# An attention, cross-attention and FFN layer: x quantised inside the cross-attention, FFN weights transposed in its last pass, h kept in PSUM

## The edit

The x of the FFN is quantised in the cross-attention steps, 512 tokens at a time, out of the residual tile `res` that the layer norm wrote, and stored in a tensor of its own (`xq_d`). The FFN slots load it ready. The FFN weights are scaled and rounded in earlier steps, and are transposed in 9 fills among the groups of step 15 (the first three in step 14's last groups). The loop over steps has one step more, and the slots -2 to 3 of the FFN stand among the groups of steps 14 to 18. In a slot h stays in PSUM, where `silu * up` writes it over `up` and from where the block maximum and the normalisation read it. The add of the rounding goes from VectorE to GpSimd, and a tile leaves the pipeline one slot earlier. On TensorE the transpose of h comes after the down projection. The order of the attention's work within its groups changes too on every engine.

```diff
-        ps_h = psum[:, 4:6, :].rearrange("p b n -> p (b n)")
-        ps_x, ps_y = psum[:, 6, :], psum[:, 7, :]
+        ps_x, ps_y = psum[:, 4, :], psum[:, 7, :]
+        ps_h = psum[:, 5:7, :].rearrange("p b n -> p (b n)")
...
+        def ffn_slots(eng, slot, first, before_loop=lambda: None):
+            for n in range(first, 8):
+                one_slot(slot, n)
+            before_loop()
             with eng.Fori(0, (NT - 10) // 2) as it:
                 for j in range(2):
                     slot(it * 2 + (8 + j), j, lambda m: True, lambda m: it + (8 + j + m) // 2)
-            for n in range(NT - 2, NT + 6):
-                peeled(n)
+            for n in range(NT - 2, NT + 4):
+                one_slot(slot, n)
...
+            def transpose_weight(s, f):
+                if s != NS - 1:
+                    return
+                pe.wait_ge(wq_pool, 4 * 3)
+                if f < 2:
+                    pe.wait_ge(A.row_max.sem, A.row_max.at(2 * rows_before(NS)))
+                else:
...
             def slot(n, par, has, half):
-                if has(-4):
-                    pe.wait_ge(F.hq.sem, F.hq.value(n - 4, 1))
-                    if has(-5):
-                        pe.wait_ge(F.h_lo.sem, F.h_lo.value(n - 5, 1))
-                    for a in range(FFT):
-                        cols = P if a < FFT - 1 else FFR
-                        last = nc.tensor.transpose(ps_h[0:cols, a * P:(a + 1) * P],
-                                                   hq[par][:, a * P:a * P + cols], ident[:, :])
-                    last.then_inc(F.ht_ps.sem, 1)
                 if has(0):
+                    if not has(-1):
...
                     pe.wait_ge(F.fx_hi.sem, F.fx_hi.value(n, 1))
                     pe.wait_ge(F.fx_lo.sem, F.fx_lo.value(n, 1))
-                    for i, (bank, used, done) in enumerate(((ps_g, F.silu, F.g_ps), (ps_u, F.h, F.u_ps))):
-                        if has(-1):
-                            pe.wait_ge(used.sem, used.value(n - 1, 1))
+                    for i, (bank, done) in enumerate(((ps_g, F.g_ps), (ps_u, F.u_ps))):
+                        if has(-1) and i == 0:
+                            pe.wait_ge(F.silu.sem, F.silu.value(n - 1, 1))
+                        if has(-1) and i == 1:
+                            pe.wait_ge(F.h_steps.sem, F.h_steps.value(n - 1, 4))
...
                 if has(1):
-                    pe.wait_ge(F.xq.sem, F.xq.value(n + 1, 1))
...
+                    pe.wait_ge(F.xq_in[1 - par].sem, F.xq_in[1 - par].value(half(1), 1))
...
-                if has(-4):
-                    pe.wait_ge(F.h_hi.sem, F.h_hi.value(n - 4, 1))
-                    pe.wait_ge(F.h_lo.sem, F.h_lo.value(n - 4, 1))
...
+                if has(-3):
+                    pe.wait_ge(F.h_hi.sem, F.h_hi.value(n - 3, 1))
+                    pe.wait_ge(F.h_lo.sem, F.h_lo.value(n - 3, 1))
...
                     tiles = [(a, P if a < FFT - 1 else FFR) for a in range(FFT)]
                     split_matmul(ps_y[:, 0:HID], [(hT_hi[0:r, a, :], hT_lo[0:r, a, :]) for a, r in tiles],
                                  [(wdT[0][0:r, a, :], wdT[1][0:r, a, :]) for a, r in tiles],
                                  True, True).then_inc(F.y_ps.sem, 1)
...
+                if has(-2):
...
+                    pe.wait_ge(F.hq.sem, F.hq.value(n - 2, 3))
+                    if has(-3):
+                        pe.wait_ge(F.h_lo.sem, F.h_lo.value(n - 3, 1))
+                    for a in range(FFT):
+                        cols = P if a < FFT - 1 else FFR
+                        last = nc.tensor.transpose(ps_h[0:cols, a * P:(a + 1) * P],
+                                                   hq[par][:, a * P:a * P + cols], ident[:, :])
+                    last.then_inc(F.ht_ps.sem, 1)
...
+                    if g == 0:
+                        weigh(s - 1, 2)
+                        cross_tail(s, g)
+                        first_tiles(s, 0)
...
+                        transpose_weight(s, 3)
...
+                        transpose_weight(s + 1, 0)
+                    if g == 6:
...
+                        transpose_weight(s + 1, 1)
...
+                        first_tiles(s - 1, 1)
+                    if g == 7:
...
+                        transpose_weight(s + 1, 2)
...
+                        first_tiles(s - 1, 2)
...
+                        first_tiles(s + 1, -1)
...
+            def quant_magic(s):
...
+                c = s - NS // 2
+                magic = x_magic[:, :, :]
+                act.wait_ge(A.x_norm.sem, A.x_norm.at(c + 1))
+                nc.scalar.activation(magic, x_norm[:, :, :], ACT.Abs).then_inc(A.x_magic.sem, 1)
+                act.wait_ge(A.x_magic.sem, A.x_magic.at(3 * c + 1))
+                nc.scalar.activation(magic, magic, ACT.Relu, bias=m_low[:, :], scale=MAGIC).then_inc(A.x_magic.sem, 1)
+                act.wait_ge(A.x_magic.sem, A.x_magic.at(3 * c + 2))
+                nc.scalar.activation(magic, magic, ACT.Identity, bias=m_back[:, :], scale=1.0
+                                     ).then_inc(A.x_magic.sem, 1)
...
+            def quant_scale(s):
...
+                c = s - NS // 2
+                dve.wait_ge(A.y.sem, A.y.at(s + 1))
+                nc.vector.tensor_reduce(amax_x[:, :, :, 0], res[s % 2].rearrange("p t (b n) -> p t b n", n=BLK), X,
+                                        ALU.max, apply_absolute_value=True).then_inc(A.x_scale.sem, 1)
...
+                    dve.wait_ge(A.x_round.sem, A.x_round.at(3 * c))
+                nc.vector.tensor_scalar(scale_x[:, :, :, :], amax_x[:, :, :, :], 1.0 / 6.0, 1e-12,
+                                        ALU.mult, ALU.max).then_inc(A.x_scale.sem, 1)
+                dve.wait_ge(A.x_scale.sem, A.x_scale.at(3 * c + 2))
+                nc.vector.reciprocal(rec_x[:, :, :, :], scale_x[:, :, :, :]).then_inc(A.x_scale.sem, 1)
...
             def slot(n, par, has, half):
...
+                h = ps_u[:, :, 0:HALF]
                 if has(-1):
-                    dve.wait_ge(F.silu.sem, F.silu.value(n - 1, 1))
-                    dve.wait_ge(F.u_ps.sem, F.u_ps.value(n - 1, 1))
-                    if has(-2):
-                        dve.wait_ge(F.h_steps.sem, F.h_steps.value(n - 2, 4))
-                    nc.vector.tensor_tensor(h_f[:, :].rearrange("p (b n) -> p b n", b=2), ps_u[:, :, 0:HALF],
-                                            sg[:, :].rearrange("p (b n) -> p b n", b=2), ALU.mult
-                                            ).then_inc(F.h.sem, 1)
-                if has(-4):
-                    dve.wait_ge(F.h_hi.sem, F.h_hi.value(n - 4, 1))
+                    dve.wait_ge(F.h_steps.sem, F.h_steps.value(n - 1, 3))
+                    if has(-3):
+                        dve.wait_ge(F.hq.sem, F.hq.value(n - 3, 1))
...
+                    nc.vector.tensor_tensor(
+                        halves(xn_h[1 - par]).rearrange("p b (c n) -> p b c n", n=BLK),
+                        h.rearrange("p b (c n) -> p b c n", n=BLK),
+                        rec_h[:, :, :].rearrange("p (b c) o -> p b c o", b=2).to_broadcast([P, 2, HB // 2, BLK]),
+                        ALU.mult).then_inc(F.h_steps.sem, 1)
+                if has(-3):
...
                     nc.vector.tensor_tensor(hT_lo[:, :, :], ps_h[:, 0:FFT * P].rearrange("p (a n) -> p a n", n=P),
                                             hT_hi[:, :, :], ALU.subtract).then_inc(F.h_lo.sem, 1)
-                if has(2):
-                    dve.wait_ge(F.xf_in[par].sem, F.xf_in[par].value(half(2), 1))
...
-                    block_max(xf[par][:, :].rearrange("p (b n) -> p b n", n=BLK), F.x_steps, amax_x)
-                if has(-5):
...
+                if has(-4):
...
-                if has(-2):
-                    dve.wait_ge(F.h_magic.sem, F.h_magic.value(n - 2, 3))
...
-                    nc.vector.tensor_tensor(sum_h[par][:, :], xn_h[par][:, :], magic_h[par][:, :], ALU.add
-                                            ).then_inc(F.h_sum.sem, 1)
...
-                if has(-1):
-                    dve.wait_ge(F.h.sem, F.h.value(n - 1, 1))
...
-                    block_max(h_f[:, :].rearrange("p (b n) -> p b n", n=BLK), F.h_steps, amax_h)
+                if has(0):
+                    dve.wait_ge(F.silu.sem, F.silu.value(n, 1))
+                    dve.wait_ge(F.u_ps.sem, F.u_ps.value(n, 1))
+                    nc.vector.tensor_tensor(h, h, halves(sg[:, :]), ALU.mult).then_inc(F.h.sem, 1)
+                    dve.wait_ge(F.h.sem, F.h.value(n, 1))
...
+                    nc.vector.tensor_reduce(amax_h[:, :, :].rearrange("p (b c) o -> p b (c o)", b=2),
+                                            h.rearrange("p b (c n) -> p b c n", n=BLK), X, ALU.max,
+                                            apply_absolute_value=True).then_inc(F.h_steps.sem, 1)
                 if has(1):
...
-                if has(-1):
...
-                    block_scale(n - 1, F.h_steps, amax_h, scale_h[1 - par])
-                if has(-1):
```

(120 more changed lines are left out.)

859 lines of the change are left out of this document (450 added, 409 removed).

## The computation

```python
def fp4_quant_dequant(x):                      # BLOCK = 16
    xb = x.reshape(shape[:-1] + (shape[-1] // BLOCK, BLOCK))
    scale = jnp.maximum(jnp.max(jnp.abs(xb), axis=-1, keepdims=True) / 6.0, 1e-12)
    idx = jnp.searchsorted(_MID, jnp.abs(xb / scale))
    return (_GRID[idx] * jnp.sign(xb / scale) * scale).reshape(shape)

def fp4_linear(x, w):
    return jnp.einsum('bsk,nk->bsn', fp4_quant_dequant(x), fp4_quant_dequant(w))

x = _layernorm(x + self_attention(x))          # 4 x 1024 x 256, 16 heads of 16, causal
x = _layernorm(x + cross_attention(x, ctx))    # 154 context tokens a batch
h = jax.nn.silu(fp4_linear(x, w_gate)) * fp4_linear(x, w_up)      # 704 wide
x = _layernorm(x + fp4_linear(h, w_down))
```

## Where the time went without the edit

| | |
|---|---|
| time, median of 3 | 835.47 us (832.94 to 835.7) |
| the profiled execution's own time | 837.4 us |
| its span | 835.7 us |
| granted TensorE clock, mean | 0.928 |
| busy: TensorE matmul (PE) | 708.1 us, 85% |
| busy: VectorE (DVE) | 639.9 us, 77% |
| busy: ScalarE (ACT) | 528.2 us, 63% |
| busy: GpSimd (POOL) | 410.2 us, 49% |

### One profiled run, no edit

How to read it: one execution, slowest core, us unless ns; L and a number is a source line. 1 busy time by engine, 2 the same in 40 slices (tenths; PEclk the granted TensorE clock), 3 DMA queues, 4 the chain that set the end, 5 groups by cost and what they waited for, 6 DMA issues and landing times.

```text
span 835.7 us, 17393 instructions
## 1 busy us (share of the span) xinstructions
PE 708.1 (85%) x5948; PEld 404.5 (48%) x5948; DVE 639.9 (77%) x1350; ACT 528.2 (63%) x837; POOL 410.2 (49%) x490
## 2 busy tenths in 40 slices
PE   4368899899999899999999987567888888888865
PEld 2124456556555554444444333334565565555543
DVE  3266588868878888988977643438999999999982
ACT  3015577667778757665766474447777877778651
POOL 5502244334434411043052014148999999999942
PEclk9659899989999999999999799679999999999976
DMA  3635446746564556454623111110111111111110
GB/s 106 119 66 117 131 91 122 201 95 131 115 151 111 102 108 146 114 107 94 154 67 72 37 53 51 64 32 20 44 53 50 44 50 52 48 50 44 44 33 31
DMA packets 79437, 69.43 MB, mean 83 GB/s; under 512 B 13193, under 2 KB 78729, under 8 KB 79244
## 3 DMA queue, kind: packets, MB, share of 16 engines
q1 hardware_dynamic: 79372, 68.57, 35.0%
HBM read 45.26 MB, written 22.65 MB: 81 GB/s over the span
## 4 chain that ended last, share of the span: by engine, by line
POOL 18%; PE 17%; issue 9%; DVE 6%; ACT 3%; POOLq 0%; DVEq 0%; ACTq 0%
POOL area_f L1892 7%; POOL area_f L1902 4%; PE psum L881 3%; PE psum L879 2%; PE psum L689 2%; POOL area_f L1923 2%; POOL area_f L1894 2%; PE psum L691 2%; PE psum L690 2%; POOL rstd_f L1909 2%; PE psum L904 1%; PE psum L786 1%; DVE area_f L1735 1%; PE psum L821 1%; PE psum L916 1%
## 5 line engine op out<-in xcount | busy, mean ns | idle before, releaser
L1480 DVE TENSOR_REDUCE nmax<-psum 128x2 f32<-128x308 f32 (+4 forms) x368 | 207.3, 605 | 77.9 <-PE psum L794 48.5
L1227 ACT ACTIVATE area_f<-psum 128x1024 f32<-128x1024 f32 x128 | 131.3, 1026 | 69.3 <-PE psum L821 41.9
L689 PE MATMUL psum<-area_b 128*128 128x352 bf16 (+1 forms) x448 | 136.6, 305 | 32.4 <-DVE area_f L1667 16.5
L1798 POOL TENSOR_SCALAR_AFFINE_SELECT area_f<-area_f 128x1024 f32<-128x1024 f32 x64 | 75.5, 1179 | 126.5 <-ACT area_f L1227 126.4
L691 PE MATMUL psum<-area_b 128*128 128x352 bf16 (+1 forms) x448 | 136.3, 304 | 0.0
L690 PE MATMUL psum<-area_b 128*128 128x352 bf16 (+1 forms) x448 | 136.3, 304 | 0.0
L1892 POOL TENSOR_TENSOR area_f<-area_f 128x704 f32<-128x704 f32 (+1 forms) x64 | 77.1, 1204 | 4.4 <-DVE area_f L1710 1.9
L1819 POOL TENSOR_SCALAR var_eps<-meanvar 128x4 f32<-128x4 f32 x16 | 3.7, 229 | 150.3 <-DVE meanvar L1529 131.0
L689 PEld LDWEIGHTS psum<-area_b 128*128 128x128 bf16 x448 | 44.6, 99 | 65.6 <-DVE area_f L1667 27.2
L786 PE MATMUL psum<-k_rows,area_b 48*128 48x256 bf16 (+3 forms) x512 | 44.0, 249 | 28.2 <-DMA k_rows<-k_d 16.2
L1245 ACT COPY oT_raw<-psum 128x512 f32<-128x512 f32 x64 | 37.5, 587 | 41.7 <-PE psum L881 31.8
(11 more groups left out here) (189 smaller groups left out, 1726.2 us busy)
## 6 DMA issues: line engine op xcount, KB each, us to landing
area_b<-q_d SPq DMA_DIRECT2D x96, 128.0 KB, 4.5
area_f<-x_d SPq DMA_DIRECT2D x16, 512.0 KB, 3.9
area_f<-x_d SPq DMA_DIRECT2D x64, 128.0 KB, 2.0
area_f<-in_x SPq DMA_DIRECT2D x8, 512.0 KB, 4.0
q_d<-q_hi SPq DMA_DIRECT2D x16, 256.0 KB, 2.5
q_d<-q_lo SPq DMA_DIRECT2D x16, 256.0 KB, 2.8
area_f<-in_x SPq DMA_DIRECT2D x16, 256.0 KB, 4.2
x_d<-area_f SPq DMA_DIRECT2D x16, 256.0 KB, 3.3
```

The source lines that it names most:

```text
L689: nc.tensor.matmul(out, wh, xh, start=start and i == 0, stop=False)
L1227: nc.scalar.activation(probs[g % 4][:, 0:2, :], ps_t[:, 0:2, :], ACT.Exp).then_inc(A.probs.sem, 1)
L1480: nc.vector.tensor_reduce(nmax[s % 2][:, tt, j, g0:g0 + np_], ps_r[:, j, 0:np_ * wide].rearrange("p (g n) -> p g n", n=wide), X, ALU.max, ...
L1798: nc.gpsimd.affine_select(diagonal, diagonal, [[0, 4], [SPAN, 2], [0, 2], [1, SPAN]], ALU.is_ge, 0.0, base=0, channel_multiplier=-1).then_ ...
```

## Expected

VectorE and GpSimd were taken to bound the steady FFN, with TensorE the limit after, and TensorE to bound the cross-attention. The terms summed as 835.5 - 22 - 22 - 9 + 4 = 786 us, range 768 to 804 us.

## On the chip

The kernel now needs 4.6% less time.

The kernel after takes 796.12 us as the median of 4 runs (794.62 to 798.58). The ratio to the kernel before is 0.9538, with a 95% interval of 0.9507 to 0.9569: it is faster by 39 us. The profiled execution took 794.62 us, its span is 792.7 us. Medians here are of fast runs, so a slow one of 788.53 us is left out of the last experiment; the profiled execution of the kernel before, 837.4 us, counts as slow, 0.2% above its median.

The account below looks back on a forecast made before the run.

Parts of the forecast that it names:

- the four terms of the sum: Whole kernel: steady slots -22 us, stretch from the attention to tile 4 -22, drain -9, cross-attention +4.
- the steady slots: The 28 FFN tiles after the fourth: 0.8 us saved in each, 22 us in all.
- The slot: Steady FFN: TensorE, its work unchanged, becomes the limit and a slot falls from 8.0 to about 7.2 us.
- the 2.0 us of the normalisation of h: FFN slot on VectorE: 2.00 us beside GpSimd, expected to fall to about 0.9 us when reading PSUM.
- The attention: Cross-attention, bound by TensorE: VectorE gets about 2 us more a step, though some weight scaling leaves; +4 us.
- The transition: From the attention's last aggregate to tile 4's product, 59 us: transposes under step 15, first slots begin earlier; -22 us.
- two bursts of roughly 10 us: First FFN slots: quantising the last chunks of x puts these on GpSimd, within the stretch forecast at -22 us.
- The clock of 0.77: The 59 us after the attention's last aggregate: TensorE's clock there, with TensorE 30 of 50 us busy.
- The drain: End of the kernel: one slot shorter and with faster slots; 9 us less.
- The strongest rival of the prediction: Attention: quantising delays row maxima and masks, 16 steps each stretch 3.5 us or more; about 840 us; slower by over 0.3%: 0.04.

Follow-up runs that it names:

- the last experiment: The kernel after with the quantisation of x in the attention steps left out, the layer norm's rows stored unquantised: 778.52 us, ratio 0.9365 to the kernel before.

## Review

### Why the prediction was right, and where its terms were off

**Main cause.** The kernel is faster because a slot of the steady FFN fell from 8.01 to 6.67 us, which in the 27 slots between the products `silu * up` of tiles 4 and 31 (counted from 0) gives 34.2 of the 43.0 us that the two profiled executions differ by. Before, VectorE was full (49.25 of 50 us), partly with waiting for GpSimd; after, TensorE is busy 50.00 of 50 us and sets the slot. At least two parts of the change are needed for it. With h put back in SBUF alone the slot was 7.47 us and the kernel took 819.89 us. With the x work put back into the slots as extra load (and an add on VectorE again, which alone took 795.01 us and changed nothing) it was 7.52 us and 818.18 us. Taking x out of the slots of the kernel before, with nothing else changed, gave 833.84 us, against 832.0 us for the kernel before beside it: no gain at all. So in the new lists either part alone leaves a slot of about 7.5 us, and x out of the old lists gives nothing; h in PSUM in the kernel before was not tried. A third part is the new order of the engines' lists with a pipeline one slot shorter: it lies in the step from 8.18 us (x out of the kernel before's slots) to 7.47 us (h in SBUF in the kernel after) and was not taken apart. The last 0.80 us is the place of h.

**The direction and the time were right, the time in part by luck.** 786 us was forecast, with 768 to 804, and 796.12 measured. That VectorE and GpSimd are both full before, and that TensorE becomes the limit of the slot, is what the profiles show. So is the normalisation's length when it reads PSUM: about 0.9 us expected, 0.89 measured. But the four terms of the sum were off by 9, 6, 12 and 3 us, and partly cancelled: the steady slots gave 12 us more than forecast and the other three terms 18 us less.

**The slot: its limit right, size off.** 7.2 us was forecast and 6.67 measured, so that the term was 34 us and not 22. The step that failed was taking TensorE's work from its busy time, 44.39 of 50 us, 7.1 us a slot. A matmul of 352 columns is recorded with 0.31 us, but the next starts 0.15 us after it, so each break in the row adds an end that overlaps nothing. The starts in the trace of before had the number: the 24 matmuls of 352 columns take 3.6 us, the transposes of x about 0.2, the down projection 2.16 and the six transposes of h 0.71, which makes 6.7 us. The Trainium skill, "Perfetto Trace Analysis", section "Identifying the Most-Contended Engine", says that matmul busy time is no good measure of how near TensorE is to its peak, because matmuls are pipelined. That it misleads this case shows too: the same work stood as 7.1 us of busy time in a slot of 8.01 us and as 6.67 in one of 6.67.

**The reason for the 2.0 us.** The prediction took the 2.0 us of the normalisation of h as its duration beside GpSimd and used it rightly, but did not say what it was. It is a wait. The same instruction with both inputs in SBUF took 0.89 us when it began with GpSimd idle and 2.02 us when it began during a pass of GpSimd, and GpSimd's own pass went from 1.39 to 1.91 us when it came second. The Trainium skill states this in "SBUF — State Buffer", section "Who interferes with whom": a VectorE instruction with two SBUF inputs contends with a GpSimd instruction that reads SBUF, and "Issue order, not op shape, decides who blocks". The trace agrees in both directions. What the prediction missed is that VectorE's 7.9 us a slot held such waits in other instructions as well; by its own sum, taking the x work out should by itself have made the slot 1.0 us shorter, and it did not.

**The attention: +4 us forecast, +13.3 measured (to the aggregate of step 13).** The step that failed was to price only one thing. The +4 was meant for the quantisation of x, and without that quantisation the aggregate of step 13 came at the same time (511.7 against 511.6 us). What the prediction took as a relief, that the weight scaling leaves the cross-attention, can be a cost, since the work only moves to earlier steps: with that alone the kernel before took 839.95 us instead of 832, and step 13 was 6.7 us late. Up to half of that loss was one collision (a subtraction with two SBUF inputs took 3.61 us instead of 0.47 behind a rounding pass of GpSimd) which the kernel after does not have; it has another, a scale of the weights that took 2.49 us instead of 0.20. And the kernel after was already 7.5 us late in step 1 and 4.7 us in step 3, the first of these before any work on the weights, so a part of the 13.3 us belongs to the new order of the attention's own work or to the buffers' new places, which the prediction gave no term. How the 13.3 us divide stays open, as these were not tried one by one; only the quantisation of x is excluded.

**The transition: -22 us forecast, -16.3 measured.** This is the stretch from the aggregate of step 13 to the product of tile 4. The transposes did go under the last steps, and the first slots did begin before the attention's end. But the quantisation of x cost 12.8 us here: with it left out of the kernel after, the product of tile 4 came at 570.3 us instead of 583.1, and the kernel took 778.52 us. The step that failed was to name two bursts of roughly 10 us that the last chunks put on GpSimd among the first slots, and to give them no price of their own. Each was 8.6 us of work, and ScalarE's part of them stood ahead of silu in its list: for the first, three passes of 3.4 us together before silu of tile 2; for the second, a wait of 6.86 us for GpSimd and again three passes before silu of tile 4, with TensorE idle for 4.63 us. 7.0 of the 12.8 us come at the second. The clock of 0.77 and the 30 of 50 us that the prediction gave for the 59 us after the last aggregate were those of 500 to 550 us; from 527.4 to 586.1 us they are 0.80 and 36.4 of 58.7 us.

**The drain (from the product of tile 31 to the end): -9 us forecast, -5.8 measured.** It is one slot shorter, but its slots are hardly faster: the last tiles' variances come 6.8 us apart after (770.7, 777.5, 784.3 us), and 6.3 to 8.5 us apart before. The term assumed faster slots there as well.

The strongest rival of the prediction, that quantising x inside the steps makes each of 16 steps 3.5 us longer or more, did not come: up to step 13 they lost less than 1 us each on average, and none of it to x. The last two steps together took 11.6 us more than before (29.1 us became 40.7), with transposes and slots of the FFN now among them; without the quantisation of x it is 7.2 us more.

### What to carry to other kernels

Where VectorE and GpSimd are both near 100%, compare the longest and shortest records of one instruction of the same shape before adding up: here the difference was a wait, and moving one input of the instruction to PSUM, or changing who comes first, may give more than taking work away. Read TensorE's need from the starts of its matmuls, not from its busy time. When work is moved out of a full stage, look at what the in-order lists put behind it at the place where it lands: here the quantisation of x delayed the fifth tile by 12.8 us, and the kernel took 796.12 us with it and 778.52 us without.

### What the runs showed of the hardware

Removing 1.05 of 7.9 us of work from a full engine left it as full as it was: with x unquantised VectorE showed 48.92 of 50 us busy, against 49.25, with a slot that was no shorter. A `tensor_scalar` over 44 values, which reads one tensor only, took 0.17 us or 1.68 us beside a pass of GpSimd recorded as begun 0.03 to 0.05 us before it, so one input less is no protection for this instruction. A subtraction of 308 values took 0.47 us, or 3.61 us behind a pass of GpSimd over 1536 values. A `tensor_reduce` over 704 values in SBUF, which has one input, took 0.88 us on average in the same full slots before, and 0.88 us was its longest in the whole run, so it did not wait.
